# One block for two LoRA layers and paged attention, with half of layer two placed inside the first projection and packed router logits

## Chip, cores, metric

One core of a Trainium2 chip. The metric is the device time of one execution in microseconds (us); the median of several runs is what counts.

## What is computed

Tokens `x` are 8 sequences of 128 tokens of 512 features. Two LoRA layers come first, then attention with 32 query and 8 key heads over 512 cached and 128 new keys, then a third LoRA layer; each pair has a residual.

```python
def _L0_cond_ref(x, language_ids, W, Wr, A, B):      # layer one
    logits = jnp.einsum('btd,ed->bte', x, Wr) + bias[:, None, :]
    topw, topi = jax.lax.top_k(logits, 2)            # softmax of two -> gates
    h = jnp.einsum('btd,erd->bter', x, A)
    return jnp.einsum('btd,od->bto', x, W) + 2.0 * jnp.einsum('bter,bte,eor->bto', h, gates, B)
...
x = x + _L0_ffn_ref(_L0_cond_ref(x, ...), ...)       # layer two: 15 routes, its 8 largest kept
x = x + _L1_ffn_ref(_L1_cond_ref(x, ...), ...)       # attention, then layer three
```

## The kernel before

**Precision.** Every fp32 operand of a matmul is split into a high and a low part of type fp32r: ScalarE copies the high part, VectorE or GpSimd subtracts it to get the low part. `mm3` (L285) issues three matmuls for each product: high by high, high by low, low by high.

**Blocks.** `build` (L128) runs three blocks one after the other: `first_block` (L461, layers one and two), `attention` (L685) and `last_layer` (L1218). Each block holds one instruction stream for each engine, and all engines meet between two blocks. Inside a block the order on an engine is the program's; semaphores order the engines among each other.

**A layer** (`layer_tensor`, L353; class `LayerTensor`, L296) works on two halves of 512 tokens. TensorE's order is `hidden(0)`, `logits(0)`, `logits(1)`, `hidden(1)`, `turn_logits`, three `base(0, o)`, `turn_gates(0)`, the fourth `base`, four `experts(0, o)`, then the same for half one with `base` and `experts` in turn. `base` is 12 matmuls of 128x512, `experts` is 3, `logits` 12 with only 8, 15 or 32 columns of weights. The logits go over ScalarE (L419) to a transpose (L325), and VectorE makes the gates (layer two: L639 to L658, then L457 widens them). Between layer one and these gates VectorE also computes the rope tables (`tables`, L225: two operations, then four parts in two buffers, each stored to DRAM by SyncE, L178; parts three and four wait for the stores of one and two).

**Between the layers and attention.** The output of layer two is split (ScalarE L582, VectorE L670) and stored to DRAM (L521). SyncE loads `xs[0]` back (L525). In the new block ScalarE splits the first head group's weights, which lie in `prob`, into high parts (eight chunks of 128x640, L881) and VectorE makes the low parts (L966); GpSimd gathers the first keys and values (L811) and clears `att` (L816).

**Attention** runs 64 steps of one head group and sequence. `body(i, prev, cur, nxt)` on each engine overlaps three steps: the projection of step i+1 (`project`, L1076), the scores and softmax of step i and the values and output of step i-1. Step -1 has only the projection; in step 0 nothing stands in the place of the values. GpSimd's order in a step is the split of one chunk of the next head group (L809), the rope of q (L829, L836), the low part of v (L842), two gathers, the norms (L855 to L866) and two gathers; in step -1 it gathers four tiles at the end. SyncE loads the weights, `xs`, rope and mask of later steps.

**Layer three** turns the attention output, then runs logits (L311), the router's chain on VectorE (L1309 to L1322, with one power on GpSimd, L1263) and the transposes that it releases (L1356). GpSimd waits for the load of the residual and adds its parts (L1265). The residual comes in 16 transfers that SyncE issues at the block's start (L1252).

Of the kernel before, what the change touches and what calls it, by code (L numbers as in the profile page):

```python
# [31 lines left out]
P = 128  # L32
# [85 lines left out]
class Ahead:  # L118


    def __init__(self, sb):
        self.xs = [sb(f"xs{p}", [P, 2 * DM], F32R) for p in range(2)]
        self.page_row = sb("page_row", [P, SEQS * KT], I32)
        self.page_in, self.row_of = sb("page_in", [P, SEQS * KT], I32), sb("row_of", [P, SEQS * KT], I32)
        self.head_no = sb("head_no", [P, KVH * KT], I32)


def build(nc, t):  # L128
    top = ExitStack()
    with top:  # L130
# [10 lines left out]
        first_block(nc, t, ps, cst, ones, prob, ahead, x1_split, rope_tab, mask_tab)  # L141
        att = top.enter_context(nc.sbuf_tensor("att", [P, SEQS, DM], F32))
# [3 lines left out]
        attention(nc, t, ps, cst, prob, ahead, w_hi, w_lo, x1_split, rope_tab, mask_tab, att)  # L146
# [3 lines left out]
class Tables:  # L150
# [24 lines left out]
    def store_tables(self, sp):  # L175
        for j in range(4):
            sp.wait_ge(self.tabbed, j + 1)
            sp.dma_start(self.rope_tab[:, :, j * P:j * P + P].rearrange("b p k -> p b k"), self.part[j % 2][:, :, :]).then_inc(self.tab_stored[j % 2], 16)  # L178

# [61 lines left out]
class Layer:  # L241


    def __init__(self, sb, name, routes, placed=None):
# [3 lines left out]
        self.route_hi, self.route_lo = (sb(name + n, [P, CT, routes], F32R) for n in ("_route_hi", "_route_lo"))  # L248
# [9 lines left out]
class Work:  # L258


    def __init__(self, sb, sem, name):
        self.hid = sb(name + "_hid", [P, 2, HALF])
        self.gate = sb(name + "_gate", [P, SEQS, EXP])
        self.gate_wide = sb(name + "_gate_wide", [P, SEQS, P])
        self.hg = sb(name + "_hg", [P, 2, HALF])
        self.hg_hi, self.hg_lo = sb(name + "_hg_hi", [P, 2, HALF], F32R), sb(name + "_hg_lo", [P, 2, HALF], F32R)
# [29 lines left out]
class LayerTensor:  # L296
# [14 lines left out]
    def logits(self, h):  # L311

        L = self.L
        self.pe.wait_ge(self.wk.route_lo_done, self.k + 1)
        for c in range(CT):
            ins = mm3(self.pe, self.ps[0:L.routes, 7 - h, :], (L.route_hi[:, c, :], L.route_lo[:, c, :]),
                      (self.x_hi[h][:, c, :], self.x_lo[h][:, c, :]), c == 0, c == CT - 1)
        ins.then_inc(self.wk.logits_wide, 1)

    def turn_logits(self):  # L320

        n = self.L.routes
# [30 lines left out]
def layer_tensor(pe, k, ps, ident, x_hi, x_lo, L, wk, ident_in=None):  # L353

    part = LayerTensor(pe, k, ps, ident, x_hi, x_lo, L, wk)
# [22 lines left out]
    for o in range(CT):  # L378
        part.experts(0, o, o)
    for o in range(CT):  # L380
# [5 lines left out]
    part.experts(1, CT - 1, CT - 1)  # L386

# [25 lines left out]
def layer_logits_scalar(act, k, ps, L, wk):  # L413
# [3 lines left out]
    for h in range(2):  # L417
        act.wait_ge(wk.logits_wide, 2 * k + h + 1)
        act.activation(wk.hg[0:L.routes, h, :], ps[0:L.routes, 7 - h, :], ACT.Copy).then_inc(wk.logits_copied, 1)  # L419
# [41 lines left out]
def first_block(nc, t, ps, cst, ones, prob, ahead, x1_split, rope_tab, mask_tab):  # L461
    ident, iota = cst[:, C_ID:C_ID + P], cst[:, C_IOTA:C_IOTA + EXP]
    with ExitStack() as ctx:
        sb = lambda n, s, d=F32: ctx.enter_context(nc.sbuf_tensor(n, s, d))
        sem = lambda n: ctx.enter_context(nc.semaphore(n))
        x = sb("x", [P, CT, TOK])


        first, second, other = ([sb(f"split{i}_{n}", [P, CT, HALF], F32R) for n in ("hi", "lo")] for i in range(3))
        x_hi, x_lo = zip(first, second)  # L470
        y_hi, y_lo = zip(first, other)
        raw_w = sb("raw_w", [P, CT, DM + P])
        raw_b = sb("raw_b", [P, DM])
        tab = Tables(sb, sem, cst, rope_tab, mask_tab)
        L = [Layer(sb, "cond0", EXP), Layer(sb, "ffn0", NR1)]
        wk = Work(sb, sem, "b0")
        lang, lang_f = sb("lang", [P, SEQS], I32), sb("lang_f", [P, SEQS])
        base_b, route_b = sb("base_b", [P, CT]), sb("route_b", [P, NR1])
        emap, emap_f = sb("emap", [P, NR1], I32), sb("emap_f", [P, NR1])
        onehot = sb("onehot", [P, EXP, NR1])  # L480
        lg0, bias0 = sb("lg0", [P, SEQS, EXP]), sb("bias0", [P, SEQS, EXP])
        t2 = top2_buffers(sb, "t2")
        lg1, pr1, rest1 = (sb(n, [P, SEQS, NR1]) for n in ("lg1", "pr1", "rest1"))
        st1 = sb("st1", [P, 3, SEQS])
        best1 = sb("best1", [P, SEQS, 8])
        spread = sb("spread", [P, SEQS, EXP, NR1])
        s_x, s_w, s_small = [sem("x_in0"), sem("x_in1")], [sem("w_in0"), sem("w_in1")], sem("small_in")
        x_hi_done, w_hi_done, chain, exp_in, exp_out, stored, group_in, x1_lo_done, route_in, pages_in, page_rows, half_stored, ahead_in = (
            sem(n) for n in ("x_hi_done", "w_hi_done", "chain", "exp_in", "exp_out", "stored", "group_in", "x1_lo_done", "route_in", "pages_in", "page_rows", "half_stored", "ahead_in"))
        block = ctx.enter_context(nc.Block())  # L490

        @block.sync
        def _(sp):
            def load_w(k):
                sp.dma_start(raw_w[:, :, :], t[L[k].name + "_w"]).then_inc(s_w[k], 16)
                sp.dma_start(raw_b[:, :], t[L[k].name + "_lb"]).then_inc(s_w[k], 16)

            load_w(0)
            for k in range(2):
                sp.dma_start(L[k].route_w[:, :, :], t[L[k].name + "_route"]).then_inc(route_in, 16)  # L500
            for h in range(2):
                sp.dma_start(x[:, :, halves(h)], t["x"][:, :, halves(h)]).then_inc(s_x[h], 16)
            for dst, src in ((lang[:, :], t["lang"]), (base_b[:, :], t["ffn0_b"]), (route_b[:, :], t["ffn0_route_b"]),
                             (emap[:, :], t["emap"])):
                sp.dma_start(dst, src).then_inc(s_small, 16)
            tab.load(sp, t)
            for dst, src in ((ahead.page_in, "pages"), (ahead.row_of, "row_of"), (ahead.head_no, "head_no")):
                sp.dma_start(dst[:, :], t[src]).then_inc(pages_in, 16)
            sp.wait_ge(wk.split_w, 2)
            load_w(1)  # L510

            sp.dma_start(prob[:, :, :, :].rearrange("p a h k -> p (a h k)").rearrange("p (a n) -> p a n", a=SEQS),
                         t["att_w"][0:SEQS, :, :].rearrange("a p n -> p a n")).then_inc(group_in, 16)
            tab.store_masks(sp)
            tab.store_tables(sp)
            for h in range(2):
                for o in range(CT):
                    sp.wait_ge(x1_lo_done, 4 * h + o + 1)
                    for j, part in enumerate((x_hi, x_lo)):
                        at = j * DM + o * P  # L520
                        sp.dma_start(x1_split[4 * h:4 * h + 4, :, at:at + P].rearrange("b p n -> p b n"),  # L521
                                     part[h][:, o, :].bitcast(F32).rearrange("p (b n) -> p b n", b=4)).then_inc(half_stored if h == 0 else stored, 16)
                if h == 0:
                    sp.wait_ge(half_stored, 16 * 2 * CT)
                    sp.dma_start(ahead.xs[0][:, :].bitcast(F32), x1_split[0]).then_inc(ahead_in, 16)  # L525
            sp.wait_ge(stored, 16 * 2 * CT)
            sp.wait_ge(ahead_in, 16)
            for p in range(2):
                sp.wait_ge(tab.mask_stored[p], 16 * 4)
                sp.wait_ge(tab.tab_stored[p], 16 * 2)  # L530
            sp.wait_ge(group_in, 16)

        @block.gpsimd
        def _(pool):
            tab.lengths(pool)
            tab.masks(pool)

            pool.wait_ge(pages_in, 48)
            pool.tensor_scalar(ahead.page_row[:, :], ahead.page_in[:, :], PSIZE * KVH, None, ALU.mult).then_inc(page_rows, 1)
            pool.wait_ge(page_rows, 1)  # L540
            pool.tensor_tensor(ahead.page_row[:, :], ahead.page_row[:, :], ahead.row_of[:, :], ALU.add)
            pool.wait_ge(w_hi_done, CT + 2)
            pool.tensor_tensor(L[1].w_lo[:, :, :], raw_w[:, :, :], L[1].w_hi[:, :, :].bitcast(F32), ALU.subtract).then_inc(wk.split_w, 1)
            pool.wait_ge(w_hi_done, CT + 3)
# [935 lines left out]
```

## Time and profile before

| what | value |
|---|---|
| median of 3 runs | 1306.6 us (1305.71 to 1310.45) |
| profiled execution: own time, span | 1305.91 us, 1303.8 us |
| TensorE busy | 1250.1 us, 96% of the span |
| VectorE, ScalarE, GpSimd busy | 930.9, 845.1, 845.2 us |
| mean granted clock of TensorE | 0.985 |

The span runs from the first to the last instruction; the execution's own time is 2.1 us longer. Busy time is an average over stages, so the rows below go by stage. A clock of 1.00 is TensorE's 2.4 GHz level, 0.50 the 1.2 GHz level.

### The profile page before, as it was taken

To read this page: it belongs to the slowest core of one execution; us is meant where nothing else is said; L and a number is where in the kernel's file an instruction comes from. 1 tells how busy PE (TensorE), PEld (TensorE's weight loads), DVE (VectorE), ACT (ScalarE), POOL (GpSimd) and SP (SyncE) were. 2 spreads that over 40 slices of the span, in tenths; PEclk is the share of its full clock that TensorE was granted. 3 is DMA by queue.
4 is the path that set the end of the run, shared out by engine and by line. 5 is a ranking of instruction groups with operands and counts; after the bars stand their busy time and mean duration, and the time that the engine had idled before them with its cause. 6 is when DMAs were issued, how large, how long until landed. Compare 5 with 4: busy or idle time off the path is not lost. (4 is left out here: it accounts for less than half of the span.)

```text
span 1303.8 us, 27975 instructions
## 1 busy us (share of the span) xinstructions
PE 1250.1 (96%) x7280; PEld 1077.8 (83%) x7280; DVE 930.9 (71%) x2086; ACT 845.1 (65%) x2123; POOL 845.2 (65%) x982
## 2 busy tenths in 40 slices
PE   5994899999999999999999999999999999999969
PEld 3783788888888888888888888888888888888747
DVE  6464677777777777777777777777777777777664
ACT  4223677777777777776777777777777776777510
POOL 3505777777777777777777777777777777777130
PEclk9996899999999999999999999999999999999989
DMA  8245333333333333333333333333333323332051
GB/s 291 75 129 182 107 102 117 117 117 121 121 111 118 109 102 112 117 116 121 116 115 114 102 104 119 115 120 121 119 112 115 105 100 117 116 121 77 1 133 65
DMA packets 77267, 149.60 MB, mean 115 GB/s; under 512 B 10816, under 2 KB 31680, under 8 KB 76992
## 3 DMA queue, kind: packets, MB, share of 16 engines
q1 hardware_dynamic: 64960, 115.80, 26.8%
q0 software_dynamic: 12288, 33.57, 8.1%
q8 instruction: 10, 0.16, 0.0%
q14 instruction: 9, 0.07, 0.0%
HBM read 138.32 MB, written 11.01 MB: 115 GB/s over the span
## 5 line engine op out<-in xcount | busy, mean ns | idle before, releaser
L802 POOL DMA_INDIRECT kv<-in_kv,rows x256 | 260.9, 1019 | 107.3 <-POOL rows L797 52.9
L985 DVE CUSTOM_DVE_ANT_0 prob<-ps,mask,r_q 128x640 f32<-128x640 f32 x256 | 225.2, 880 | 87.1 <-PE ps L289 83.9
L892 ACT ACTIVATE prob<-prob,top 128x640 f32<-128x640 f32 x256 | 210.7, 823 | 103.5 <-DVE top L985 103.3
L888 ACT ACTIVATE pt_hi<-ps 128x512 fp32r<-128x512 f32 x320 | 191.6, 599 | 121.4 <-PE ps L1092 121.4
L974 DVE TENSOR_TENSOR pt_lo<-ps,pt_hi 128x512 fp32r<-128x512 f32 x320 | 220.1, 688 | 65.0 <-ACT pt_hi L888 60.9
L1092 PE MATMUL ps<-cst,prob 128*128 128x128 f32 x1280 | 192.3, 273 | 2.3 <-DVE prob L1001 2.2
L287 PE MATMUL ps<-w_hi,xs 128*128 (+1 forms) x512 | 180.2, 352 | 13.7 <-DVE w_lo L966 12.0
L1092 PEld LDWEIGHTS ps<-cst,prob 128*128 128x128 f32 x1280 | 158.0, 141 | 37.9 <-DVE prob L1001 1.6
L287 PE MATMUL ps<-kt_hi,qt_hi 128*128 128x320 f32 x512 | 179.9, 351 | 1.4 <-DVE kt_lo L1051 1.0
L289 PE MATMUL ps<-w_hi,xs 128*128 (+1 forms) x512 | 175.1, 342 | 0.0
L288 PE MATMUL ps<-w_lo,xs 128*128 (+1 forms) x512 | 174.2, 340 | 0.0
L289 PE MATMUL ps<-kt_hi,qt_lo 128*128 128x320 f32 x512 | 158.6, 310 | 0.0
L288 PE MATMUL ps<-kt_lo,qt_hi 128*128 128x320 f32 x512 | 157.8, 308 | 0.0
L1128 PE MATMUL ps<-pt_lo,v_hi 128*128 128x512 f32 x320 | 127.7, 399 | 0.6 <-DVE pt_lo L974 0.6
L1126 PE MATMUL ps<-pt_hi,v_lo 128*128 128x512 f32 x320 | 126.0, 394 | 0.0
L1125 PE MATMUL ps<-pt_hi,v_hi 128*128 128x512 f32 x320 | 126.0, 394 | 0.0
L287 PEld LDWEIGHTS ps<-w_hi,xs 128*128 128x128 f32 x512 | 97.5, 190 | 28.0 <-DVE w_lo L966 12.4
L1001 DVE TENSOR_SCALAR prob<-prob,inv 128x640 f32<-128x640 f32 x192 | 115.0, 599 | 6.8
L289 PEld LDWEIGHTS ps<-w_hi,xs 128*128 128x128 f32 x512 | 97.4, 190 | 11.7
L1135 PE MATMUL ps<-w_hi,ot_hi 128*128 (+1 forms) x256 | 106.2, 415 | 0.8 <-ACT ot_hi L942 0.8
L288 PEld LDWEIGHTS ps<-w_lo,xs 128*128 128x128 f32 x512 | 97.9, 191 | 8.6
L842 POOL TENSOR_TENSOR v_lo<-kv,v_hi 128x640 fp32r<-128x640 f32 x64 | 100.7, 1573 | 4.2 <-ACT v_hi L919 4.2
(239 smaller groups left out, 2830.3 us busy)
## 6 DMA issues: line engine op xcount, KB each, us to landing
xs<-x_split SPq DMA_DIRECT2D x64, 512.0 KB, 3.2
mask<-mask_tab SPq DMA_DIRECT2D x64, 320.0 KB, 3.9
w_raw<-in_att_w SPq DMA_DIRECT2D x63, 320.0 KB, 2.8
rope<-rope_tab SPq DMA_DIRECT2D x64, 256.0 KB, 3.6
kv<-in_kv,rows POOLq DMA_INDIRECT x256, 3.0
prob<-in_att_w SPq DMA_DIRECT2D x1, 2560.0 KB, 12.5
mask_tab<-mask_part SPq DMA_DIRECT2D x8, 320.0 KB, 2.3
x<-in_x SPq DMA_DIRECT2D x2, 1024.0 KB, 8.2
```

The source lines that it names most:

```text
L287: pe.matmul(out, lhs[0], rhs[0], start=start, stop=False)
L288: pe.matmul(out, lhs[0], rhs[1], start=False, stop=False)
L289: return pe.matmul(out, lhs[1], rhs[0], start=False, stop=stop)
L802: pool.indirect_dma_start(kv[p][:, j, :], None, t["kv"], bass.IndirectOffsetOnAxis(ap=rows[p][:, j:j + 1], axis=0)).then_inc(kv_in[p], 16)
L888: act.activation(out, ps[:, bank, 0:width], ACT.Copy).then_inc(hi_done, 1)
L892: act.activation(prob[:, i.parity, h, :], prob[:, i.parity, h, :], ACT.Exp, bias=top[:, h:h + 1], scale=-1.0, accum_out=den[:, h:h + 1]).t ...
L974: dve.tensor_tensor(out, ps[:, bank, 0:width], hi_part.bitcast(F32), ALU.subtract).then_inc(lo_done, 1)
L985: dve.tensor_tensor_reduce(prob[:, p, h, :].rearrange("p (a k) -> p a k", a=2), ps[:, BANK_S + 2 * (h % 2):BANK_S + 2 * (h % 2) + 2, 0:KEY ...
L1092: ins = pe.transpose(ps[:, bank, n * P:n * P + P], block_ap, ident)
L1125: pe.matmul(out, v_hi[v][:, j, :], p_hi, start=(j == 0), stop=False)
L1126: pe.matmul(out, v_lo[v][:, j, :], p_hi, start=False, stop=False)
L1128: pe.matmul(out, v_hi[v][:, j, :], p_lo, start=False, stop=(j == KT)).then_inc(pv_done, 1)
```

## The change

The first two layers become a class, `FirstLayers`, whose parts are called inside the attention block, so the barrier between them is gone. The layers' weights and split tokens lie in the places of `w_hi` and `w_lo`, and the attention buffers share places with theirs. The diff, cut to its core:

```diff
-        first_block(nc, t, ps, cst, ones, prob, ahead, x1_split, rope_tab, mask_tab)
+            first = FirstLayers(nc, t, sem, ps, cst, ones, prob, ahead, (w_hi, w_lo), w_hi_done, x1_split, rope_tab, mask_tab)
...
     def logits(self, h):
         for c in range(CT):
-            ins = mm3(self.pe, self.ps[0:L.routes, 7 - h, :], (L.route_hi[:, c, :], L.route_lo[:, c, :]),
-                      (self.x_hi[h][:, c, :], self.x_lo[h][:, c, :]), c == 0, c == CT - 1)
+            for part in (self.x_hi, self.x_lo):
+                ins = self.pe.matmul(self.ps[0:2 * L.routes, 7 - h, :], L.route_both[:, c, :], part[h][:, c, :],
+                                     start=(c == 0 and part is self.x_hi), stop=(c == CT - 1 and part is self.x_lo))
...
+def layer_logits_joined(dve, out, ps, routes):      # used by all three layers
+    both = ps[:, 7, 0:2 * SEQS * routes].rearrange("p (b s e) -> p b e s", b=SEQS, s=2)
+    return dve.tensor_reduce(out, both, AX.X, ALU.add)
...
 (ScalarE, FirstLayers.scalar, behind the last y_hi of layer one)
+        act.wait_ge(self.group_in, 16)
+        group_hi(range(0, 5))                        # w_hi chunks 0 to 4, 128x640 each
+        layer_logits_scalar(act, 1, ps, L[1], wk)
...
+        layer_hidden_scalar(act, 1, ps, wk)
+        group_hi(range(5, SEQS))
+        layer_gated_scalar(act, 1, 0, wk)
...
+    def finish_scalar(self, act):
+        act.wait_ge(self.wk.out_done, 16)
+        for o in range(CT):
+            act.wait_ge(self.wk.bank_free, 12 + o + 1)
+            act.activation(self.x1_hi[1][:, o, :], self.x[:, o, halves(1)], ACT.Copy).then_inc(self.wk.out_hi, 1)
...
+    def finish_vector(self, dve, part):
+        if part == 0:
+            for o in range(CT - 1):
+                self.add_residual(dve, 1, o, LAST_BANK[o])
+        else:
+            self.add_residual(dve, 1, CT - 1, LAST_BANK[CT - 1])
+            for o in range(CT):
+                self.x1_low(dve, 1, o)
...
 (TensorE, FirstLayers.tensor; layer_tensor now returns behind experts(0, 3) of layer two)
+        self.last.base(1, 0, LAST_BANK[0])
+        self.last.turn_gates(1)
+        self.last.base(1, 1, LAST_BANK[1])
+        pe.wait_ge(self.x1_lo_done, CT)
...
+    def finish_tensor(self, pe, part):
+        if part == 0:                                # behind the first Q projection
+            pe.wait_ge(self.wk.bank_free, 8 + LAST_BANK[2] + 1)
+            self.last.base(1, 2, LAST_BANK[2])
+        elif part == 1:                              # behind the first K and V projection
+            for o in range(3):
+                self.last.experts(1, o, LAST_BANK[o])
+        elif part == 2:                              # behind the transposes of q and the cached keys
+            pe.wait_ge(self.wk.gated, 4)
+            self.last.base(1, 3, LAST_BANK[3])
+        else:                                        # behind the transpose of the new keys
+            self.last.experts(1, 3, LAST_BANK[3])
...
 (GpSimd, behind FirstLayers.gpsimd)
             gather(Step(0), range(KT))
-            for n_split in (5, SEQS):
-                pool.wait_ge(first_lo_done, n_split)
-                pool.sem_inc(w_lo_done, 5 if n_split == 5 else SEQS - 5)
-                if n_split == 5:
-                    pool.memset(att[:, :, :], 0.0).then_inc(cleared, 1)
+            for w in range(SEQS):
+                at = slice(w * CHUNK, (w + 1) * CHUNK)
+                pool.wait_ge(w_hi_done, w + 1)
+                pool.tensor_tensor(w_lo[:, at], first.group[:, w, :], w_hi[:, at].bitcast(F32), ALU.subtract).then_inc(w_lo_done, 1)
+            first.tab.wait_stored(pool)
...
+                if cur and not prev:                 # end of step 0
+                    pool.wait_ge(first.x1_lo_done, 2 * CT)
+                    pool.memset(att[:, :, :], 0.0).then_inc(cleared, 1)
...
 (VectorE)
-            for w in range(SEQS):
-                dve.tensor_tensor(w_lo[:, at], first_group[:, w, :], w_hi[:, at].bitcast(F32), ALU.subtract).then_inc(first_lo_done, 1)
+            first.vector(dve)
+            dve.wait_ge(w_lo_done, SEQS)
...
 (project: steps 0 and 1 read the tokens from the split halves in SBUF, not from xs)
+                    if held_back:
+                        x = [part[0][:, c, n.off * P:n.off * P + P] for part in (first.x1_hi, first.x1_lo)]
...
 (ScalarE, every step with a step before it, ahead of split_w)
+                    if prev:
+                        act.wait_ge(first.stored, 16 * 2 * CT)
...
 (SyncE: half one's stores stand at the end of step 0, the reload of xs[0] is gone)
+                if not prev:
+                    first.store_x1(sp, 1, first.stored)
+                    sp.wait_ge(first.stored, 16 * 2 * CT)
...
 (layer three, VectorE)
-            link(dve.tensor_tensor(hid[:, :, :], ps[:, 7, 0:SEQS * GH].rearrange("p (b e) -> p b e", b=SEQS), row(0), ALU.add))
+            link(layer_logits_joined(dve, hid[:, :, :], ps, GH))
+            link(dve.tensor_tensor(hid[:, :, :], hid[:, :, :], row(0), ALU.add))
```

## Rows read from the trace of the kernel before

**Rows 1.** Windows: length; busy us of PE, PEld, DVE, ACT, POOL; PEclk; DMA share, GB/s

```profile
27.90:98.10 70.20, 70.20 (x321) 54.41 (x320) 37.21 (x110) 17.89 (x29) 20.65 (x10) 1.00 0.32 102
98.10:110.20 12.10, 0.17 (x1) 0.00 (x0) 5.90 (x10) 5.11 (x9) 2.51 (x4) 0.65 0.62 173
110.20:123.20 13.00, 8.45 (x33) 6.31 (x34) 6.00 (x11) 5.61 (x19) 10.26 (x12) 0.76 0.53 178
123.20:142.60 19.40, 13.68 (x66) 11.65 (x66) 10.00 (x23) 9.54 (x28) 15.87 (x20) 0.76 0.33 112
142.60:1239.70 1097.10, 1092.33 (x6560) 957.35 (x6559) 821.69 (x1828) 785.63 (x2005) 778.40 (x928) 1.00 0.33 110
1258.70:1268.10 9.40, 0.04 (x1) 0.00 (x0) 9.33 (x3) 0.00 (x0) 8.79 (x1) 0.69 0.00 0
1268.10:1272.60 4.50, 4.44 (x15) 3.42 (x16) 1.22 (x2) 0.00 (x0) 0.00 (x0) 0.52 0.00 0
```

**Rows 2.** TensorE in order of time: start us, us, engine, line, operation

```profile
27.92 0.66 PE L325 MATMUL ps<-cst,b_hg 8*128 8x8 f32 x8
...
60.17 0.39 PE L287 MATMUL ps<-split_hi,ffn_route_hi 128*15 128x512 f32 x1
...
68.61 0.67 PE L325 MATMUL ps<-cst,b_hg 15*128 15x15 f32 x8
...
77.72 0.60 PE L341 MATMUL ps<-cst,b_gate_wide 128*128 128x128 f32 x4
...
83.71 0.40 PE L287 MATMUL ps<-split_hi,ffn_w_hi 128*128 128x512 f32 x1
...
120.05 0.60 PE L1195 MATMUL ps<-cst,kv 128*128 128x128 f32 x4
...
142.58 0.61 PE L287 MATMUL ps<-kt_hi,qt_hi 128*128 128x320 f32 x1
```

**Rows 3.** ScalarE in order of time, layers one and two and the weight split

```profile
25.93 1.05 ACT L419 ACTIVATE b_hg<-ps 8x512 f32<-8x512 f32 x2
...
56.87 1.29 ACT L579 ACTIVATE split_hi<-ps 128x512 fp32r<-128x512 f32 x2 [2.90 <-PE ps L289]
...
106.35 5.12 ACT L881 ACTIVATE w_hi<-prob 128x640 fp32r<-128x640 f32 x8 [6.05 <-PEq L463]
```

**Rows 4.** VectorE in order of time: rope tables, then the gates of layer two

```profile
59.04 0.43 DVE L228 TENSOR_SCALAR turns<-sin 128x512 f32<-128x512 f32 x1 [0.15 <-DVE split_lo L632]
...
65.35 1.29 DVE L237 TENSOR_TENSOR table_part<-cos,normw 128x512 f32<-128x512 f32 x2 [3.09 <-DMA rope_tab<-table_part]
...
69.31 0.28 DVE L639 TENSOR_TENSOR lg<-ps,route_b 128x120 f32<-128x120 f32 x1 [1.17 <-PE ps L325]
...
76.41 0.69 DVE L457 COPY b_gate_wide<-b_gate 128x1024 f32<-128x1024 f32 x1
```

**Rows 5.** Groups of the low weight split and of the normalisation (busy, mean ns)

```profile
L809 POOL TENSOR_TENSOR w_lo<-w_raw,w_hi 128x640 fp32r<-128x640 f32 x3 | 4.7, 1583 | 0.1
L1001 DVE TENSOR_SCALAR prob<-prob,inv 128x640 f32<-128x640 f32 x192 | 115.0, 599 | 6.8
```

**Rows 6.** GpSimd and VectorE at the same time, in step 0

```profile
134.12 1.56 POOL L842 TENSOR_TENSOR v_lo<-kv,v_hi 128x640 fp32r<-128x640 f32 x1
...
134.30 1.73 DVE L1001 TENSOR_SCALAR prob<-prob,inv 128x640 f32<-128x640 f32 x1
```

**Rows 7.** Layer three in order of time: TensorE, VectorE and GpSimd

```profile
1243.97 0.47 PE L287 MATMUL ps<-w_hi,ffn_route_hi 128*32 128x512 f32 x1
...
1253.17 0.42 DVE L1309 TENSOR_TENSOR ghid<-ps,small 128x256 f32<-128x256 f32 x1 [7.08 <-PE ps L325]
...
1258.39 0.42 DVE L1320 TENSOR_TENSOR ghid<-ghid,small 128x256 f32<-128x256 f32 x1
1258.69 8.80 POOL L1265 TENSOR_TENSOR x<-x,prob 128x4096 f32<-128x4096 f32 x1 [0.80 <-DMA prob<-x_split]
1258.85 8.93 DVE L1321 TENSOR_TENSOR ghid<-ghid,small 128x256 f32<-128x256 f32 x1
```

More of the change, by code:

```diff
@@ L682, with attention @@
 SPARE = slice(KEYS // 2, KEYS // 2 + P)
-def attention(nc, t, ps, cst, prob, ahead, w_hi, w_lo, x1_split, rope_tab, mask_tab, att):
+def attention(nc, t, ps, cst, prob, ahead, w_hi, w_lo, w_hi_done, w_lo_done, x1_split, rope_tab, mask_tab, att, first):
     ident = cst[:, C_ID:C_ID + P]
@@ L749, in _ @@
         def _(sp):
+            first.sync(sp)
             def load_w(w):
@@ L771, in body @@
                 if not nxt:
+                    return
+                if not prev and not cur:
+                    sp.wait_ge(first.wk.gated_lo, 4)
+                    sp.wait_ge(w_lo_done, 7)
+                    load_w(Step(8))
+                    load_mask(Step(0))
+                    sp.wait_ge(first.half_stored, 16 * 2 * CT)
                     return
@@ L873, in _ @@
         def _(act):
+            first.scalar(act)
             def split_w(w):
@@ L957, in body @@
                     act.activation(kt_hi[:, CACHE:KEYS], ps[:, BANK_KN, SPARE], ACT.Copy).then_inc(kn_hi_done, 1)
+                if not cur and nxt:
+                    first.finish_scalar(act)
             run(act, body)
@@ L1017, in body @@
                                       cosine, ALU.mult).then_inc(q_cos, 1)
+                if not cur and nxt:
+                    first.finish_vector(dve, 0)
                 if prev:
@@ L1057, in body @@
                                       ALU.subtract).then_inc(kn_lo_done, 1)
+                if not cur and nxt:
+                    first.finish_vector(dve, 1)
                 if prev:
@@ L1070, in _ @@
         def _(pe):
+            first.tensor(pe)
             def group_base(m):
@@ L1151, in body @@
                 if nxt:
-                    if not n.first:
-                        pe.wait_ge(x_in[n.parity], n.half(n.parity) * 16)
+                    if prev:
+                        pe.wait_ge(x_in[n.parity], n.half() * 16)
                     if cur:
@@ L1163, in body @@
                     project(n, qkv_base, 0, DM, ps[:, BANK_P, :], q_done)
+                    if not cur:
+                        first.finish_tensor(pe, 0)
                 if prev:
@@ L1184, in body @@
                     project(n, qkv_base, QW, 2 * P, ps[:, BANK_P, 0:2 * P], kv_done)
+                    if not cur:
+                        first.finish_tensor(pe, 1)
                 if prev:
@@ L1196, in body @@
                     ins.then_inc(kc_turned, 1)
+                    if not cur:
+                        first.finish_tensor(pe, 2)
                 if prev:
@@ L1210, in body @@
                     pe.transpose(ps[:, BANK_KN, SPARE], k_a[:, :], ident).then_inc(kn_turned, 1)
+                    if not cur:
+                        first.finish_tensor(pe, 3)
                 if prev:
```

498 lines of the change are left out of this document (261 added, 237 removed).

## Prediction
> **What bounds the kernel now.** I read the page first: TensorE is busy 96% of the span, so only stages where it is not can give much. The windows say which [rows 1]. From 27.90 to 98.10 it has no idle time. Then 12.1 us pass with 0.17 us of matmul, from 110.2 to 123.2 it is busy 8.45 of 13.0 us at a mean clock of 0.76, and in step 0 (123.2 to 142.6) 13.68 of 19.4 us at 0.76. From 142.6 to 1239.7 it idles 4.8 us in 1097, so a step that starts earlier there ends earlier by as much. Layer three has one hole, 1258.7 to 1268.1, and after it 4.5 us at a clock of 0.52, close to the lower level of 1.2 GHz. I forecast by the time at which step one's scores start, 142.58 now [rows 2], and then by the hole of layer three.
>
> **Packed logits.** In layer two, 24 logits and 12 hidden matmuls take 60.17 to 68.61 [rows 2], 0.2344 us each though the logits fill 15 columns, so a packed pair (30 columns) should cost what one cost. A layer loses 8 matmuls, 1.9 us. In layer one only 0.9 counts: TensorE would turn the logits at 27.92 - 1.9 = 26.0 [rows 2], but ScalarE, held by the sines, copies them until 26.98 [rows 3]. Layer two gets its 1.9, so its turn comes at 65.8 instead of 68.61 and its gate turn at 74.9 instead of 77.72 [rows 2]. Each layer pays one more VectorE operation from PSUM over twice the columns. No row shows it; the 256-column read of L1309 takes 0.42 [rows 7], so 0.4 to 0.85, and as the columns double I take 0.7 in layer three and 0.45 for the 240 columns of layer two. Layer one's falls into time in which TensorE still has three bases to run.
>
> **The weight split moves.** ScalarE's eight high halves cost 0.64 each (5.12 for 8 [rows 3]). Five now stand right behind layer one's last output copy, which ends at 56.87 + 1.29 - 0.9 = 57.3; the first is done at 57.9. ScalarE is idle there and loses nothing. The low halves go from VectorE to GpSimd at 1.58 each [rows 5], the first from 57.95; gathering step 0's keys in front of them costs nothing, since GpSimd is busy 20.65 of the 70.2 us up to 98.1 [rows 1]. But VectorE starts the rope tables at 59.04 - 0.9 = 58.15 [rows 4], and the two engines get in each other's way: a TENSOR_SCALAR that began 0.18 us after a GpSimd subtraction of this very shape took 1.73 us and ended 0.35 us after it [rows 6]. The mean of 192 such operations, 0.599 [rows 5], hides that, as few begin at such a moment. The Trainium skill, SBUF — State Buffer, section "Who interferes with whom", states it as an exclusive lock for the whole instruction, also for VectorE operations with two SBUF inputs; by the rule the tables wait as below, by the mean row they would not, and the time would be 10 us lower.
>
> I take the long row. Five subtractions (about 1.5 us once their turn has come) and five table operations alternate, each VectorE operation ending about 0.3 us after its blocker: 57.95 + 5 x 1.5 + 4 x 0.3 = 66.6, two more operations to 67.7. That end stood at 65.35 - 3.09 = 62.26 [rows 4], 61.4 with the 0.9: 6.3 late. From there the tables took 5.9 more (62.26 to 69.31 - 1.17 = 68.14, mostly the stores of the first two parts [rows 4]), so they end at 73.6 and not before the logits come. The gate chain took 69.31 to 77.10 [rows 4], 7.8; with 0.45 for the join and 1.5 for three of its operations that meet the last three low halves (ScalarE releases them behind the exponential), gates are ready at 73.6 + 9.75 = 83.35. TensorE stands at the gate turn from 74.9 to 83.4, 8.5 us idle. Bounds: 0.6 us idle without any collision, some 12 if GpSimd wins more often.
>
> Behind idle stretches of 12.1 and 9.4 us the clock was 0.76 and 0.52 over the next 13.0 and 4.5 us [rows 1], so half the speed of 4.5 us is lost: 2.2. The second half's start, 83.71, stood 6.0 behind the gate turn [rows 2]; now T = 83.4 + 6.0 + 2.2 = 91.6.
>
> **The moved half.** Its 60 matmuls (14 us) now run between the steps of the first projection, in order from T: base 2.8, gate turn 0.4, base 2.8, Q 2.8, base 2.8, K and V 1.4 (half the columns), nine expert matmuls 2.1, four transposes 0.5. So the transposes of the cached keys start at T + 15.6. The waits that were bare (Q's copy and cosine, the norm of k) lie under the bases; x's low halves for the first Q come under the first two bases. The barrier, the reload of `xs[0]` and the 12.1 us go. VectorE's three residual additions come between the cosine and the new keys; they end at T + 16.2 and delay the new keys by one, but the last base covers that until T + 19. From these transposes to step one's scores it took 120.05 to 142.58, 22.5 [rows 2], set by GpSimd, busy 15.87 of step 0's 19.4 us [rows 1]; I keep it, plus 0.1 for a new collision (the split of chunk 8 against the first normalisation). Half one's four low halves and ScalarE's four copies at the start of step 0 delay the first minimum by 1.6 us, which that chain covers. Scores of step one: T + 38.2 = 129.8, a gain of 142.58 - 129.8 = 12.8.
>
> Without price: the clearing of `att` at the end of GpSimd's step 0, covered by GpSimd's idle 29% from 142.6 on [rows 1], else late for one rope; half one's stores on SyncE, behind which the load of chunk 10 waits, needed a step later; ScalarE's added wait in each step, long met when reached; the waits for the table stores, met by T.
>
> **Layer three.** Logits start at 1243.97 [rows 7] as now. The first half saves 0.9; the second then waits for its inputs until 1246.15, so the turn is 1.5 earlier. The join and the separate addition cost 0.75 more, so the chain runs 0.7 earlier. That decides a race. GpSimd's sum of the residual starts at 1258.69, when its last transfer lands, and VectorE's L1321, issued 0.16 later, waits 8.8 us for it [rows 7]. Now L1321 is issued at 1258.13 and the last operation of the chain at 1258.58: 0.1 us before GpSimd. If it wins, TensorE turns the hidden values 9.2 us earlier, and with the 2.2 of lost clock returned and a wait of 0.2 less the gain is 11.6; if it loses, 0. I take the win, by a hair.
>
> **Sum.** 12.8 + 11.6 = 24.4 against the profiled execution's own 1305.9: 1281.5. It ran 0.7 below the median of 1306.6, so the forecast is 1282.
>
> **Rivals.** (a) Race lost: GpSimd starts 0.1 to 0.5 us before VectorE's last operation, for instance because the join takes 0.85. Then layer three gains nothing: 1306.6 - 12.8 = 1294. For it: the margin is 0.1 and transfers vary by more. Chance 0.33, against 0.38 for my forecast. (b) No collision in layer two: VectorE begins first or is held only briefly. TensorE idles 0.6, T = 81.5, gain 22.9: 1284 with the race lost, 1272 with it won. For it is only the mean of 0.599 [rows 5]. 0.20 in all, 0.10 each. (c) The gain is given back further: GpSimd keeps the lock through its subtractions, the gates come 20 us late, and with the race lost 1300 to 1307; 0.05. (d) Slower: the added wait in each step costs TensorE. With (b)'s 22.9 gained and 62 steps it decides from 0.37 us a step; at 0.7, one weight copy of ScalarE, 62 x 0.7 - 22.9 gives 1327. Against it: ScalarE is idle for 28% of 142.6 to 1239.7, and TensorE waited 4.8 us there [rows 1]. 0.04.
>
> **Numbers.** Range 1274 to 1297: it holds (a) and the forecast with 3 us for T on each side, and half of (b), 0.8 in all; 1272, (c) and (d) are left out. About 0.5%, 6.5 us, is what a measurement can tell from no change. Faster by more: 0.38 + 0.33 + 0.20 = 0.91; within: 0.05; slower: 0.04.
>
> **What would show it.** Right: in the new trace TensorE idles 6 to 11 us ahead of the gate turn of layer two, with VectorE's table operations at 1.5 to 2 us each beside GpSimd's low halves; no idle stretch of 12 us behind layer two; step one's scores near 130; TensorE's hole in layer three down from 9.4 to about 2 us. Wrong: table operations of 0.4 to 0.7 us and scores near 119 (b); a hole of 9 us or more in layer three (a); idle time in every step (d).

## The result, and the profile after

The changed kernel takes **1282.5 us** (median of 4, 1281.24 to 1284.49), the kernel before 1306.2 beside it (median of 4): ratio 0.982, 95% interval 0.981 to 0.983. The forecast was 1282. The profiled execution is the longest of the four, 1284.49 us with a span of 1282.4, so its trace shows 21.4 us less than the trace of before (1303.8), and the accounts below are made on that difference.

Three points of the trace say where the 21.4 come from. Step one's scores start at 131.86 instead of 142.58 [rows 2]: 10.7. From there to the logits of layer three it takes 1100.35 instead of 1101.39 (142.58 [rows 2] to 1243.97 [rows 7]): 1.0. From these logits to the turn of the router's hidden values it is 14.97 instead of 24.19 us (1243.97 [rows 7] to 1268.16, where TensorE's hole of [rows 1] ends): 9.2. The tail behind that gives the last 0.4. The end of the hole in the trace of before:

```profile
1268.16 1.89 PE L1356 MATMUL ps<-cst,ghid 128*32 128x128 f32 x8 [9.42 <-DVE ghid L1322]
```

Windows of after: the columns are those of [rows 1]. The first two are layer one, the third layer two around its gate turn, the next two the first projection and step 0, the last two layer three behind its idle time.

```profile
25.50:28.00 2.50, 0.55 (x9) 0.56 (x8) 0.48 (x3) 2.48 (x5) 0.00 (x0) 1.00 1.01 367
28.00:32.00 4.00, 4.00 (x12) 3.14 (x12) 3.55 (x30) 1.02 (x3) 3.13 (x2) 0.57 0.19 75
60.00:92.00 32.00, 24.90 (x104) 18.68 (x103) 23.64 (x51) 7.83 (x15) 14.23 (x8) 0.84 0.27 82
92.00:112.00 20.00, 20.00 (x102) 16.83 (x101) 10.44 (x19) 6.75 (x20) 5.17 (x9) 1.00 0.59 180
112.00:130.00 18.00, 10.95 (x61) 9.59 (x59) 10.66 (x24) 11.63 (x30) 14.71 (x17) 0.84 0.70 213
1247.00:1252.00 5.00, 4.82 (x30) 3.97 (x30) 1.34 (x2) 0.00 (x0) 4.77 (x1) 1.00 0.00 0
1252.00:1258.00 6.00, 6.00 (x24) 4.90 (x24) 4.73 (x35) 1.18 (x3) 4.18 (x1) 0.72 0.00 0
```

The 12.1 us with 0.17 us of matmul [rows 1] are gone: from 92 to 112 TensorE has no idle time. Three stretches are not what they should be: 0.55 us of matmul in 2.5 us of layer one, then 4 us at a clock of 0.57 (close to the lower level of 1.2 GHz), and 6 us of layer three at 0.72.

TensorE in order of time. In brackets stands the idle time before the instruction and what ended it.

```profile
27.47 0.64 PE L340 MATMUL ps<-cst,b_hg 16*128 16x16 f32 x8 [1.95 <-ACT b_hg L438]
...
84.00 1.12 PE L356 MATMUL ps<-cst,b_gate_wide 128*128 128x128 f32 x4 [7.10 <-DVE b_gate_wide L482]
...
119.40 0.42 PE L301 MATMUL ps<-kt_hi,qt_hi 128*128 128x320 f32 x1 [1.79 <-DVE top L1082]
...
130.49 0.47 PE L1325 MATMUL ps<-cst,k_a 128*128 128x128 f32 x1 [5.26 <-DVE k_a L1146]
...
131.86 0.61 PE L301 MATMUL ps<-kt_hi,qt_hi 128*128 128x320 f32 x1
...
1232.21 0.47 PE L331 MATMUL ps<-w_hi,ffn_route_both 128*64 128x512 f32 x1
...
1247.18 1.05 PE L1474 MATMUL ps<-cst,ghid 128*32 128x128 f32 x8 [1.64 <-DVE ghid L1440]
```

The first row is the turn of layer one's logits. 84.00 is the gate turn of layer two. The next three are step 0: a wait for the first minimum, one for the new key, and the first scores of step one. The last two frame the router of layer three.

Layer two, GpSimd's low halves among VectorE's tables:

```profile
60.14 8.75 POOL L909 TENSOR_TENSOR w_lo<-prob,w_hi 128x640 fp32r<-128x640 f32 x5 [2.43 <-ACT w_hi L578]
...
60.31 1.68 DVE L241 TENSOR_SCALAR turns<-sin 128x512 f32<-128x512 f32 x1 [0.15 <-DVE split_other_lo L676]
...
62.03 1.49 DVE L242 TENSOR_SCALAR normw<-normw 128x128 f32<-128x128 f32 x1
...
63.55 3.93 DVE L250 TENSOR_TENSOR table_part<-cos,normw 128x512 f32<-128x512 f32 x2
...
67.41 2.04 DVE L250 TENSOR_TENSOR table_part<-sin,normw 128x512 f32<-128x512 f32 x1
...
69.37 0.68 DVE L250 TENSOR_TENSOR table_part<-turns,normw 128x512 f32<-128x512 f32 x1
...
79.40 2.37 DVE L700 TENSOR_TENSOR spread<-pr,onehot 128x960 f32<-128x960 f32 x1
...
83.25 0.69 DVE L482 COPY b_gate_wide<-b_gate 128x1024 f32<-128x1024 f32 x1
```

L241 takes 1.68 us here where the same operation took 0.43 [rows 4], L250 2.0 where it took 0.65. At 69.37 the five subtractions are over and L250 takes 0.68 again. L700 at 79.40 meets one of the last three low halves.

Layer three, VectorE and GpSimd in order of time:

```profile
1246.37 0.42 DVE L1439 TENSOR_TENSOR ghid<-ghid,small 128x256 f32<-128x256 f32 x1
...
1246.83 0.29 DVE L1440 TENSOR_SCALAR ghid<-ghid 128x256 f32<-128x256 f32 x1
...
1247.23 8.96 POOL L1382 TENSOR_TENSOR x<-x,prob 128x4096 f32<-128x4096 f32 x1 [1.80 <-DMA prob<-x_split]
...
1255.06 1.18 DVE L460 CAST t_where_f<-t_where 128x64 f32<-128x64 uint32 x1
```

The chain's last operation begins 0.40 us before GpSimd's sum, which then holds up only a conversion off the path (L460, 1.18 us; 0.20 in layer one). In [rows 7] the sum came 0.16 ahead of L1321, which took 8.93.

### The profile page after: what moved, and what is told of

The parts are those of the page before. It is cut to its first block and busy times, and to the rows that moved or that the text cites. A ratio compares the mean times of both kernels' runs of the same rounds, so it can differ in the third digit from the quotient of the medians.

```text
span 1282.4 us, 27924 instructions
## 1 busy us (share of the span) xinstructions
PE 1241.0 (97%) x7256; PEld 1075.8 (84%) x7256; DVE 928.8 (72%) x2081; ACT 843.0 (66%) x2123; POOL 858.8 (67%) x990
## 5 line engine op out<-in xcount | busy, mean ns | idle before, releaser
L1082 DVE CUSTOM_DVE_ANT_0 prob<-ps,mask,r_q 128x640 f32<-128x640 f32 x256 | 224.9, 879 | 86.4 <-PE ps L303 83.4
L301 PE MATMUL ps<-w_hi,xs 128*128 (+1 forms) x496 | 171.7, 346 | 0.2
L302 PE MATMUL ps<-w_lo,xs 128*128 (+1 forms) x496 | 167.7, 338 | 0.0
L303 PE MATMUL ps<-w_hi,xs 128*128 (+1 forms) x496 | 167.7, 338 | 0.0
L923 POOL TENSOR_TENSOR q_b<-q_raw,rope 128x512 f32<-128x512 f32 x64 | 85.6, 1337 | 40.8 <-ACT q_raw L1009 36.4
L301 PEld LDWEIGHTS ps<-w_hi,xs 128*128 128x128 f32 x496 | 93.3, 188 | 13.3 <-issue 1.0
L303 PEld LDWEIGHTS ps<-w_hi,xs 128*128 128x128 f32 x496 | 93.4, 188 | 10.8
```

The costliest lines, as they stand in the source:

```text
L301: pe.matmul(out, lhs[0], rhs[0], start=start, stop=False)
L302: pe.matmul(out, lhs[0], rhs[1], start=False, stop=False)
L303: return pe.matmul(out, lhs[1], rhs[0], start=False, stop=stop)
L1082: dve.tensor_tensor_reduce(prob[:, p, h, :].rearrange("p (a k) -> p a k", a=2), ps[:, BANK_S + 2 * (h % 2):BANK_S + 2 * (h % 2) + 2, 0:KEY ...
```

## The experiments

Each was timed against the kernel before on the same chip, with four executions of its own. All but one start from the kernel after. After itself was not timed again beside them, and the median of before moved between 1305.0 and 1306.9 us from one measurement to the next, so times that differ from after's by less than about 2 us tell nothing by themselves. The edits are shortened to their core.

**1. Packing undone in layer three alone.**

```diff
-    for part in (x_hi, x_lo): matmul(ps[0:2 * routes], route_both, part)
+    mm3(ps[0:routes], (route_hi, route_lo), (x_hi, x_lo))
-    hid = tensor_reduce(ps); hid = hid + row(0)
+    hid = ps + row(0)
```

Packing means that the high and the low part of the router's weights stand side by side in one matmul, and VectorE adds the two results; this edit takes it back for one layer.

> The kernel after, with the packing undone in layer three alone (24 logit matmuls, one VectorE operation that reads PSUM and adds the row). Theory (a race for the lock between VectorE and GpSimd): after has its chain's last operation at 1246.83, 0.40 us ahead of GpSimd's sum of the residual at 1247.23; without the packing the chain comes 0.5 to 0.9 later, the sum wins, one operation of the chain takes 8 to 9 us, TensorE's hole is 9 to 10 us instead of 1.64 and a cold stretch follows: 1291 to 1294. Rival (the packing is worth its matmuls alone): 8 matmuls of 0.23 us less one VectorE operation, 1283 to 1284.

Measured: 1292.8 us (1291.63 to 1293.49), 10.3 more than after. TensorE, GpSimd and VectorE in layer three:

```profile
1246.02 8.89 POOL L1391 TENSOR_TENSOR x<-x,prob 128x4096 f32<-128x4096 f32 x1 [0.69 <-DMA prob<-x_split]
...
1246.28 8.91 DVE L1447 TENSOR_TENSOR ghid<-ghid,small 128x256 f32<-128x256 f32 x1
...
1255.58 1.89 PE L1482 MATMUL ps<-cst,ghid 128*32 128x128 f32 x8 [9.39 <-DVE ghid L1448]
```

The sum is 0.26 ahead of the chain's last operation but one, which takes 8.91, and TensorE idles 9.39. Eight matmuls and one vector operation decide over 10 us. It is a race.

**2. The sum held back, in the kernel before.** No packing, nothing moved; one wait on GpSimd.

```diff
+    pool.wait_ge(hid_ready, 1)
     pool.wait_ge(s_x1, 16 * 2 * SEQS)
     pool.tensor_tensor(x1, x1, x1_lo, ADD)
```

> The kernel before, with one wait added: GpSimd's sum of the residual in layer three starts only when the router's chain is done. Theory (the second half of the gain is the race for the lock, won by a hair in the kernel after, and nothing that the change itself needs): the operation of 8.93 us becomes 0.42, TensorE's hole shrinks from 9.42 to 1 to 2 us and the cold stretch behind it is gone, 1295 to 1297. Rival (the sum is on the path wherever it stands, or it holds up other VectorE operations as much): 1304 to 1307.

Measured: 1294.7 us (1294.04 to 1295.77), ratio 0.990 (0.989 to 0.992): 12.2 less than the 1306.9 of before beside it, and a little under the theory's range.

```profile
1259.43 0.43 DVE L1322 TENSOR_TENSOR ghid<-ghid,small 128x256 f32<-128x256 f32 x1
...
1260.24 1.05 PE L1357 MATMUL ps<-cst,ghid 128*32 128x128 f32 x8 [0.92 <-DVE ghid L1323]
...
1260.27 8.95 POOL L1266 TENSOR_TENSOR x<-x,prob 128x4096 f32<-128x4096 f32 x1 [1.79 <-DVE ghid L1323]
```

The operation that took 8.93 [rows 7] takes 0.43 and TensorE idles 0.92. So the second half of what the change gains is to be had without it. What needs the change is the part up to step one, 10.7 us.

**3. The low halves held until layer two's gates are ready.**

```diff
+    pool.wait_ge(wk.gates_wide, 2)
     for w in range(SEQS):
         pool.wait_ge(w_hi_done, w + 1)
         w_lo[w] = group[w] - w_hi[w]
```

> The kernel after, with GpSimd's eight low halves of the first group held until layer two's gates are widened. Theory (collision): the rope tables take 0.4 to 0.7 us each again, the gates are ready near 78, TensorE idles 0 to 2 us instead of 7.1 ahead of the gate turn, the second half starts near 86, and everything behind it is 5 to 8 us earlier: 1275 to 1278. Rival (the time is given back at the first projection, whose weights come late, or in step 0, which GpSimd sets): 1281 to 1284.

Measured: 1275.3 us (1274.95 to 1275.80), ratio 0.976 (0.974 to 0.978), 7.2 less than after.

```profile
60.35 1.29 DVE L250 TENSOR_TENSOR table_part<-cos,normw 128x512 f32<-128x512 f32 x2
...
66.64 1.29 DVE L250 TENSOR_TENSOR table_part<-cos,normw 128x512 f32<-128x512 f32 x2 [3.80 <-DMA rope_tab<-table_part]
...
76.58 0.69 DVE L482 COPY b_gate_wide<-b_gate 128x1024 f32<-128x1024 f32 x1
...
77.33 0.66 PE L356 MATMUL ps<-cst,b_gate_wide 128*128 128x128 f32 x4 [1.11 <-DVE b_gate_wide L482]
...
77.36 14.50 POOL L910 TENSOR_TENSOR w_lo<-prob,w_hi 128x640 fp32r<-128x640 f32 x8 [20.37 <-DVE b_gate_wide L482]
```

The tables cost 0.65 each, their end is now set by the store of the first part (3.80 us of idle time), and TensorE waits 1.11 instead of 7.10 ahead of the gate turn. The low halves still come in time for the first projection, though they now meet later VectorE operations, for which TensorE waits 0.32 and 0.47 us. In the two traces step one's scores stand 8.0 us apart (123.87 and 131.86); 0.7 of that was there when layer one ended. So the collision cost about 7 us.

**4. Packing undone in layer one alone.**

```diff
-    lg0 = tensor_reduce(ps)                # over the packed pairs
-    lg0 = 5 * bias0 + lg0
+    lg0 = 5 * bias0 + ps                   # and mm3 for the logits, as in 1
```

> The kernel after, with the packing undone in layer one alone. Theory (in layer one the packing only makes TensorE wait, and the wait costs clock): TensorE has work until about 27.4, turns the logits there without the 1.95 us of idle time, and the stretch of half speed from 28.4 to 31.7 is gone; layer one ends 1 to 2 us earlier and the time is 1280.5 to 1281.5. Rival (the packing saves its 8 matmuls): layer one ends 1.9 later, 1284.4.

Measured: 1282.8 us (1282.07 to 1283.08), no difference from after, and in neither of the two ranges. The trace sides with the theory: window 28 to 32 and the first table operation of layer two.

```profile
28.00:32.00 4.00, 4.00 (x24) 3.35 (x24) 3.00 (x29) 0.73 (x3) 3.31 (x2) 1.00 0.21 83
```

```profile
58.69 1.70 DVE L241 TENSOR_SCALAR turns<-sin 128x512 f32<-128x512 f32 x1 [0.15 <-DVE split_other_lo L683]
```

The clock is 1.00 instead of 0.57, and layer two's tables start 1.6 earlier than in the profiled execution of after (60.31), a lead that still stands at layer three (its router turn is 1.63 earlier). Whether after's other executions had the cold stretch isn't known. But the kernels of experiments 1, 3, 7, 8 and 9 have the same layer one as after. In the traces of 1, 3, 8 and 9 TensorE idles 1.40 to 2.26 us there and the window from 28 to 32 stands at 0.60 to 0.64; in that of 7 it idles 1.22 and the clock stays at 1.00. In all five layer two's tables start later than here, at 59.58 to 61.86. So packing layer one's logits gained nothing.

**5. Layer one's logits copied ahead of the sines.**

```diff
-    self.tab.sines(act)
     layer_logits_scalar(act, 0, ps, L[0], wk)
+    self.tab.sines(act)
```

> The kernel after, with ScalarE's two copies of layer one's logits moved ahead of its two sines. Theory (the packing took TensorE to the turn of layer one's logits before ScalarE, held by the sines, had copied them; the 1.95 us of idle time and the stretch at clock 0.57 behind it cost what the packing saves): TensorE does not idle ahead of that turn, the windows show clock 1.00 from 25.5 to 32, layer one ends 3 to 4 us earlier than in after, 1278.5 to 1280. Rival (layer two waits for something else, GpSimd's low halves of its weights or the tables): 1282 to 1283.

Measured: 1283.0 us (1282.55 to 1283.81): the theory's number failed. The idle time and the cold stretch went as expected, but the next wait took their place:

```profile
42.32 5.71 POOL L569 TENSOR_TENSOR w_lo<-raw_w,w_hi 128x2560 fp32r<-128x2560 f32 x1
...
45.60 2.98 DVE L416 TENSOR_TENSOR b_hg_lo<-b_hg,b_hg_hi 128x512 fp32r<-128x512 f32 x1 [0.70 <-ACT b_hg_hi L429]
...
48.63 0.50 PE L301 MATMUL ps<-b_hg_hi,w_hi 128*128 128x512 f32 x1 [1.78 <-DVE b_hg_lo L416]
...
58.60 1.70 DVE L241 TENSOR_SCALAR turns<-sin 128x512 f32<-128x512 f32 x1 [0.15 <-DVE split_other_lo L675]
```

GpSimd's subtraction of layer two's weights (5.71 us) holds up the low half of the gated hidden values, 2.98 us instead of 0.69, until it ends at 48.03. In the trace of after the same low half, issued at 48.71, took 1.57, and TensorE waited 0.38 us for it; in experiment 4 it took 1.01. Tables start at 58.60, as in experiment 4: the earlier layer one gets there, the longer it waits for this one instruction.

**6. The same with that subtraction cut into four.**

```diff
-    pool.tensor_tensor(w_lo, raw_w, w_hi, SUBTRACT).then_inc(split_w, 1)
+    for c in range(CT): ins = pool.tensor_tensor(w_lo[c], raw_w[c], w_hi[c], SUBTRACT)
+    ins.then_inc(split_w, 1)
```

> The kernel with the logits copies ahead of the sines (as in the run before), and GpSimd's one subtraction of 5.7 us for the low halves of layer two's weights cut into four. Theory (what the earlier logits gain in layer one is given back at VectorE's low half of the gated hidden values, which waits 2.3 us for the end of that one subtraction, to 48.0): it now waits 1.4 us at most, TensorE's idle time of 1.78 near 46.9 falls below 0.6, layer two's tables start 1.2 to 1.8 earlier than 58.60, and the time is 1281 to 1282. Rival (the four pieces take turns with VectorE and end later, so that layer two waits for its weights): tables start at 58.6 or later, 1283 or more.

Measured: 1281.2 us (1279.97 to 1281.97), ratio 0.981 (0.979 to 0.982). The time lies in the theory's range, but not by its sum. Tables start 2.6 earlier than in experiment 5, more than expected, and the gates lose most of it again:

```profile
56.04 0.43 DVE L241 TENSOR_SCALAR turns<-sin 128x512 f32<-128x512 f32 x1 [0.15 <-DVE split_other_lo L677]
...
58.06 8.53 DVE L250 TENSOR_TENSOR table_part<-sin,normw 128x512 f32<-128x512 f32 x1
...
58.37 7.66 POOL L910 TENSOR_TENSOR w_lo<-prob,w_hi 128x640 fp32r<-128x640 f32 x5
```

One table operation stands through all five low halves, 8.53 us, where after's took turns with them. TensorE idles 8.50 ahead of the gate turn, at 81.14 only 2.9 earlier than in after, although layer one gave 4.3.

**7. The moved half put back ahead of the first projection.**

```diff
     if not cur:
+        for part in range(4): first.finish_tensor(pe, part)
     project(n, qkv_base, 0, DM, ...)
-    if not cur: first.finish_tensor(pe, 0)   # and parts 1 to 3 further down
```

> The kernel after, with the last half of layer two put back ahead of the first projection on TensorE (two bases and four groups of expert matmuls, 8.4 us, run before Q instead of between Q, K and V, the transposes and the new key). Theory (these matmuls cover waits that are bare without them): Q starts 8.4 later, but Q's copy and cosine, its rope and the norm of k are then bare, and half one's residuals no longer stand in step 0's way; the transposes of the cached keys come about 6.4 later, the new keys 5.4, step one's scores 4 to 6.5: 1286 to 1289. Rival one (nothing is covered that GpSimd's step 0 would not cover anyway): 1282 to 1284. Rival two (all 8.4 us and more are lost): 1291 to 1295.

Measured: 1291.5 us (1288.48 to 1292.51), 9.0 more than after.

```profile
85.55 1.12 PE L356 MATMUL ps<-cst,b_gate_wide 128*128 128x128 f32 x4 [7.09 <-DVE b_gate_wide L482]
...
113.14 0.35 PE L301 MATMUL ps<-w_hi 128*128 128x256 f32 x1 [2.10 <-DVE q_a L1113]
...
138.61 0.47 PE L1322 MATMUL ps<-cst,k_a 128*128 128x128 f32 x1 [4.47 <-DVE k_a L1146]
...
139.97 0.61 PE L301 MATMUL ps<-kt_hi,qt_hi 128*128 128x320 f32 x1
```

K and V's projection now waits 2.10 us for Q's cosine. Step one's new key is turned 8.1 later than in after (130.49), but the gate turn ahead of the edit was 1.55 late already (layer one's wait of experiment 5, this time 2.46 us), so the edit itself costs 6.6 in the trace: just above the theory's 4 to 6.5, and below the 8.4 or more of rival two. The time alone does not say that: 1291.5 is above the theory's 1286 to 1289 and in rival two's range, and the late gate turn accounts for only 1.55 of it. Rival one is out.

This kernel also splits the gain up to step one. From the gate turn of layer two to step one's scores before takes 64.86 us (77.72 to 142.58 [rows 2]), this kernel 54.42, after 47.86. So 10.4 us come with the joined block and the weights that are split earlier in it, 6.6 with the moved half; after's gate turn stands 6.3 later than before's, which leaves 10.7.

**8. Step one's gather moved to where GpSimd is idle.**

```diff
+    gather(Step(1), range(KT))           # behind the low halves
     first.tab.wait_stored(pool)
-    if more: gather(m, range(KT))        # in the step ahead of step 0
```

> The kernel after, with GpSimd's gather of step one's cached keys and values moved from its step 0 to right behind the low halves of the first group, where it is idle from 83.2 to 102.8. Theory (step 0 is set by GpSimd's order of work): step 0's list on GpSimd loses 6.8 us (111.94 to 118.75), its next operations then wait for ScalarE's copy of Q near 117.6, the new key is roped 3 to 4 us earlier and step one's scores start near 128 instead of 131.86: 1278 to 1280. Rival (step 0 is set by the softmax chain of VectorE and ScalarE): 1282 to 1283.

Measured: 1284.5 us, but from 1280.90 to 1288.96, and one of the seven executions of before on this chip took 1295.48, the others 1304.91 to 1308.30. The median is above both ranges. In the trace, which is of the shortest execution, the mechanism is there: GpSimd starts the split of the next weights 3.9 us earlier (118.79 in after), held up only by ScalarE, and the new key is turned at 127.33, 3.2 earlier.

```profile
114.87 1.68 POOL L903 TENSOR_TENSOR w_lo<-w_raw,w_hi 128x640 fp32r<-128x640 f32 x1 [3.16 <-ACT w_hi L979]
...
127.33 0.33 PE L1327 MATMUL ps<-cst,k_a 128*128 128x128 f32 x1 [2.79 <-DVE k_a L1148]
```

**9. The early gather with the sum held back**, experiments 8 and 2 in one kernel.

```diff
     first.tab.wait_stored(pool)            # the gather of step one ahead of it
+    pool.wait_ge(hid_ready, 1)             # in layer three, ahead of the sum
```

> The early gather of step one's keys together with the sum of the residual held behind the router's chain. Theory (the early gather gains about 3 us, and its four times, 1280.9 to 1289.0, were spread because the race in layer three was lost in some of them): the times lie within 2.5 us of each other, at 1278 to 1281. Rival (the spread comes from somewhere else, the gather's own transfers): they are spread over 5 us or more again, with a median of 1283 or more.

Measured: 1280.5 us (1279.15 to 1282.16). The spread falls from 8.1 to 3.0 us, somewhat over the 2.5 expected, and the median lies where the theory had it. That before won the race in its one short execution fits, as 1295.48 is close to experiment 2. That the spread of experiment 8 was the race fits only in part: a lost race cost 10.3 us in experiment 1, and the four times lie 1.8, 5.4 and 8.1 above the lowest. No trace of those executions shows it.

**10. Four edits together**: those of 2, 3 and 5, and the gather right behind step 0's.

```diff
     gather(Step(0), range(KT))
+    gather(Step(1), range(KT)); pool.wait_ge(wk.gates_wide, 2)
```

> The kernel after with four edits: the low halves held until layer two's gates are widened, the logits copies ahead of the sines, step one's gather right behind step 0's gather, and the sum of the residual in layer three behind the router's chain. Theory (the costs stand in different stages and add up): 7.2 + 3.5 + 3.5 + 0, 1267 to 1271. Rival (the earlier stages free time that step 0 takes back, since its longest chain stays): 1272 to 1276.

Measured: 1275.7 us (1275.28 to 1276.13), no better than the low halves alone: the theory fell. The time is in the rival's range, but step 0 took nothing back. Its trace has the tables 1.0 earlier than experiment 3, but beside the gathers the store of the second part landed late (a wait of 1.83 behind one of 3.03), and the gates were ready no earlier. The early gather then brought 1.1 us up to layer three, where 8 us at a clock of 0.79 followed the same 1.65 us of idle time that experiment 3 passed at 1.00.

**11. Five edits together.**

```diff
     gather(Step(0), range(KT))
+    pool.wait_ge(tabbed, 4); gather(Step(1), range(KT))
+    pool.wait_ge(wk.gates_wide, 2)       # then the low halves
```

with the copies ahead of the sines, the subtraction in four and the sum held back.

> Five edits on the kernel after: low halves held until layer two's gates are widened; step one's gather in the time in which GpSimd then waits, once the rope tables are done, so that it does not load the DMA queues while the tables are stored; logits copies ahead of the sines; the subtraction of layer two's weights in four; the sum of the residual behind the router's chain. Theory (the run with four edits lost its gain in layer one to the long subtraction and 1.2 us to table stores that landed late beside the gathers): tables start near 57, gates near 75, TensorE idles under 1 us ahead of the gate turn, step one's scores start near 117: 1269 to 1273. Rival (the stores of the tables set the gates whatever stands beside them): 1274 to 1276.

Measured: **1270.2 us** (1269.78 to 1271.24), ratio 0.973 (0.971 to 0.975): 12.2 less than after, 35 less than before.

```profile
55.55 0.43 DVE L241 TENSOR_SCALAR turns<-sin 128x512 f32<-128x512 f32 x1 [0.15 <-DVE split_other_lo L677]
...
62.81 1.29 DVE L250 TENSOR_TENSOR table_part<-cos,normw 128x512 f32<-128x512 f32 x2 [3.93 <-DMA rope_tab<-table_part]
...
73.67 0.66 PE L356 MATMUL ps<-cst,b_gate_wide 128*128 128x128 f32 x4 [1.52 <-DVE b_gate_wide L482]
...
117.45 0.61 PE L301 MATMUL ps<-kt_hi,qt_hi 128*128 128x320 f32 x1
```

Tables start 4.8 earlier than in after, the gate turn stands 10.3 earlier and step one's scores 14.4. The 1.52 us of idle time ahead of the gate turn are more than the theory's 1: the third part of the tables waits 3.93 us for a store, as the rival has it, but the time is the theory's. What each of the four edits besides experiment 3's gives of the last 5 us was not measured one by one.

## Why the prediction was right

**The race: right, to a hundredth, and by luck in its margin.** From the logits to the chain's last operation the working has 1258.58 - 1243.97 = 14.61 us; the trace has 14.62. The sum came 15.02 behind the logits instead of 14.72, as the transfers landed later, so the margin was 0.40 and not 0.1. TensorE's hole fell from 9.42 to 1.64 us and the turn came 9.2 earlier, as worked out. Experiment 1 shows what the packing's 0.7 us are worth there, experiment 2 that the order of two instructions is enough. In the traces of experiments 3 to 8, which leave the race open, the chain was ahead by 0.13 to 1.34 us. Rival (a) is what experiment 1 shows, with the race lost by 0.26.

**Layer three's returned clock: the term was mis-sized.** I added 2.2 + 0.2 us for clock and a wait that would not be lost; 0.4 came. The 1.64 us that are left are followed by 6 us at 0.72, which is 1.7 us at full speed.

**The collision: right.** Gates were ready at 83.94 (83.35 worked out), TensorE turned them at 84.00 (83.4), it idled 7.1 us (8.5), and the cold stretch behind took 2.75 (2.2; the second half starts at 92.75, that is 8.75 behind the turn instead of 6.0). From the first subtraction to the end of the tables' first two parts it took 9.9 us (9.75 worked out); from there to the end of the tables 4.4, where I had kept the 5.9 of before, since the first part was stored during the last slow operation (the wait for it is 0.45 us instead of 3.09 [rows 4]). Experiment 3 takes the collision away and gets 7.2 us back. Here the rule of the Trainium skill, SBUF — State Buffer, section "Who interferes with whom", an exclusive lock for the whole instruction, agrees with the trace (1.68 us for 0.43, about 2.0 for 0.65), and the mean row of 0.599 [rows 5] would have misled. Rival (b) is out.

**Layer one: wrong.** "In layer one only 0.9 counts" was the step that failed. Its last output copy ends at 59.43 instead of 58.16 [rows 3], 1.3 later and not 0.9 earlier. I had let TensorE wait about a microsecond for ScalarE's copies and cost that at its length; it waited 1.95, then ran 4 us at 0.57, another 1.7, and waited 0.38 more for the low half that experiment 5 shows. Experiment 7's trace has the 0.9 as I had it: TensorE idles 1.22 there, the clock stays at 1.00, and layer one's first gate turn comes at 36.05 instead of 37.00; the wait of 2.46 behind it then takes more than that. Matmuls saved ahead of a fixed event became idle time, and in five of six traces with this layer one a stretch at 0.57 to 0.64 followed. The 2.2 us were partly made good by the collision's shorter idle time: T, the start of the second half, is 92.75 for 91.6.

**The moved half: right.** Cached keys are turned at T + 15.3 (15.6 worked out), and the waits of Q, K and V are covered, since TensorE has no idle time from the gate turn to the first scores. Experiment 7 prices the cover at 6.6 us. Step one's scores are at T + 39.1 (38.2). The term that was mis-sized is the 22.5 + 0.1 from the cached keys on, which took 23.8: GpSimd, whose list releases the new key, goes through it without a wait for another engine from 110.67 on, but the list got longer.

```profile
112.91 2.49 DVE L722 TENSOR_TENSOR w_lo<-x,w_hi 128x512 fp32r<-128x512 f32 x4
...
112.96 1.57 POOL L896 DMA_INDIRECT kv<-in_kv,rows  x1 [0.82 <-POOL rows L891]
...
114.84 1.39 POOL L896 DMA_INDIRECT kv<-in_kv,rows  x1 [0.30 <-issue]
```

Beside half one's four low halves, which I had let delay only the first minimum, two gathers take 1.57 and 1.39 us; in before they took 1.07 and 0.96. In experiment 7 the one gather issued among these low halves took 2.65. The rope of q and the low half of v grew by 0.45 beside the normalisations, where I had put 0.1. That GpSimd sets step 0 is borne out by experiment 8: with four gathers out of its list the new key is 3.2 us earlier.

**Rivals (c) and (d).** (c), GpSimd keeping the lock through its list, did not happen in after; experiment 6 shows that it can. (d), the wait added in each step, is out: steps one to the end take 1.0 us less than before. I had held their length for unchanged; about 0.5 of this is a warmer clock in the first 5 us of step one (0.76 for 0.65), the rest stays open.

**The sum.** 12.8 became 10.72, with 1.04 from the steps behind it that I had not counted, and 11.6 became 9.64: 21.4 for 24.4 in the profiled execution. The forecast of 1282 met the median because the other three executions were 1.3 to 3.3 us shorter than the profiled one; why isn't known. That it came within half a microsecond is luck.

## What to carry to other kernels

Before crediting a shortened chain, look for what it races: one long instruction of the engine that shares a lock can make 0.7 us worth 10, and a wait that fixes the order gets the same gain without the race. Work moved onto GpSimd is not free beside VectorE operations that need the lock; put it behind the last of them. Work saved in front of an event that another engine sets only turns into idle time, and behind it TensorE may run at the lower clock for a while.

## What was not expected

- One VectorE operation waited through five GpSimd subtractions in a row (8.53 us, experiment 6), while in after and in experiment 4 the same operations alternated with them one by one. In experiment 6 it was issued at 58.06, ahead of the first subtraction and beside the last gather. What decides who is next isn't settled.
- The granted clock fell some us after an idle time and not at its end: in after it was 1.00 from 1247 to 1252 and 0.72 from 1252 to 1258. And the same 1.65 us were followed by 1.00 throughout in experiments 3, 8 and 9. What sets these apart isn't known; a hole's price in clock is not the same from one kernel to the next.
- What VectorE reads from PSUM passed GpSimd's instructions unhindered: in layer three L1442 took 1.21 us inside the sum, as it did in the kernel before outside it (L1324, 1.21).
